# Head of a two-layer transformer kernel: constants behind the first rows of x, shorter row scales, late stores, key rows by Pool

**Profile.** How to read it: one execution, slowest core, us unless ns; L and a number is a source line. 1 busy time by engine, 2 the same in 40 slices (tenths; PEclk the granted TensorE clock), 3 DMA queues, 4 the chain that set the end, 5 groups by cost and what they waited for, 6 DMA issues and landing times. The chain is left out here.

```text
span 3264.1 us, 52462 instructions
## 1 busy us (share of the span) xinstructions
PE 3086.6 (95%) x18776; PEld 2470.0 (76%) x18776; DVE 1298.5 (40%) x2268; ACT 1324.3 (41%) x2317; POOL 938.9 (29%) x746
## 2 busy tenths in 40 slices
PE   7699999887799999999999998999999999999978
PEld 5444444356688888888888887888888888888866
DVE  6677776626322222223222234223222232222258
ACT  4256666631343333433333343433333334333321
POOL 4411111102332332333233332333333333233221
PEclk9789999998899999999999998999999999999989
DMA  4411211000111111111111111111111111111101
GB/s 134 114 26 26 38 26 38 14 1 17 55 36 51 35 45 45 35 35 40 47 39 43 44 35 36 36 35 46 41 39 50 36 35 35 51 35 45 45 20 52
DMA packets 97286, 135.40 MB, mean 41 GB/s; under 512 B 23924, under 2 KB 44148, under 8 KB 97208
## 3 DMA queue, kind: packets, MB, share of 16 engines
q1 hardware_dynamic: 97208, 134.36, 14.3%
HBM read 121.87 MB, written 12.06 MB: 41 GB/s over the span
## 5 line engine op out<-in xcount | busy, mean ns | idle before, releaser
L1443 PE MATMUL bank<-l_xT_hi,l_w_T 128*128 128x512 f32 x3072 | 788.8, 399 | 0.0
L1443 PEld LDWEIGHTS bank<-l_xT_hi,l_w_T 128*128 128x128 f32 x3072 | 556.0, 188 | 104.0
L1373 DVE TENSOR_TENSOR l_sc<-bank,l_mask 128x512 f32<-128x512 f32 x128 | 88.6, 692 | 955.1 <-PE bank L1499 942.0
L1443 PE MATMUL bank<-l_xT_lo,l_w_T 128*128 128x512 f32 x1536 | 412.7, 390 | 0.0
L710 ACT ACTIVATE att_exp<-bank 128x512 f32<-128x512 f32 x576 | 322.5, 597 | 203.1 <-PE bank L803 196.3
L1240 POOL TENSOR_TENSOR l_w_T<-l_w_raw,l_w_T 128x512 fp32r<-128x512 f32 x198 | 255.6, 1292 | 513.2 <-ACT l_w_T L1285 513.1
L748 DVE TENSOR_REDUCE att_max<-bank 128x1 f32<-128x640 f32 (+6 forms) x352 | 345.9, 1025 | 107.3 <-PE bank L788 104.0
L1443 PEld LDWEIGHTS bank<-l_xT_lo,l_w_T 128*128 128x128 f32 x1536 | 288.4, 188 | 63.9
L1443 PE MATMUL bank<-l_o_T,l_y_hi 128*128 128x512 f32 x1024 | 324.1, 393 | 7.3 <-DVE l_y_lo L1345 7.3
L1443 PE MATMUL bank<-l_v_T,l_xT_hi 128*128 128x256 f32 x2048 | 295.0, 285 | 3.4 <-DVE l_xT_lo L1004 3.4
L1314 ACT ACTIVATE l_v<-bank 128x256 f32<-128x256 f32 x256 | 98.1, 383 | 492.6 <-PE bank L1443 492.6
(11 more groups left out here) (222 smaller groups left out, 4584.2 us busy)
## 6 DMA issues: line engine op xcount, KB each, us to landing
l_w_raw<-in_L_attn_qkv_w SPq DMA_DIRECT2D x198, 256.0 KB, 3.2
l_w_raw<-in_L_attn_gate_w SPq DMA_DIRECT2D x66, 256.0 KB, 2.6
l_o_raw<-in_L_attn_out_w SPq DMA_DIRECT2D x33, 512.0 KB, 3.6
query_parts<-att_exp SPq DMA_DIRECT2D x48, 128.0 KB
att_QT<-query_parts SPq DMA_DIRECT2D x16, 384.0 KB, 5.7
X<-in_L_attn_x SPq DMA_DIRECT2D x4, 1024.0 KB, 11.1
att_QT<-query_parts SPq DMA_DIRECT2D x16, 256.0 KB, 5.6
l_mask<-in_decay SPq DMA_DIRECT2D x32, 128.0 KB, 2.1
```

The lines of the kernel that those rows point to most:

```text
L1373: dve.tensor_tensor(sc[:, half(s)].rearrange("p (c n) -> p c n", n=P), ps_a[n % NA][:, :].rearrange("p (c n) -> p c n", n=P), mask[:, h, : ...
L1443: mm = pe.matmul(out, lhs, rhs, start=(n == 0), stop=(n == len(pairs) - 1))
```

**Timings so far.**

- three runs: 3268.4 us median, 3267.42 to 3271.03
- span of the profiled execution: 3264.1 us, 52462 instructions
- PE busy: 3086.6 us, 95% of the span
- DVE, ACT, POOL busy: 1298.5, 1324.3, 938.9 us
- DMA: 135.40 MB, mean 41 GB/s

**Reference program.**

```python
x = x + _L0_attn_ref(_layernorm(x), Wq, Wk, Wv, Wo)      # 32 heads of 16, 8 key heads, rope, causal softmax
x = x + _L0_ffn_ref(_layernorm(x), kernel, bias)
x = x + _L1_attn_ref(_layernorm(x), ...)                 # 32 heads of 128, linear attention with decay
x = x + _L1_ffn_ref(_layernorm(x), ...)                  # 512x512 with a routed low-rank part
```

**Modification.** Four edits, all ahead of the first softmax exponential.

**Constants.** The constants block is gone. SP loads the identity and the mask inside `project_qkv`, behind the first block of x and ahead of the weights; PE waits for both ahead of its first transpose, and DVE makes the two bf16 casts behind `scale(1)`.

**Row scales.** `row_scales` takes the place of `layernorm_scales` and of the offset operation for the four blocks of `project_qkv`: eleven DVE operations instead of fourteen. The first three don't wait for each other; three stand between them and the square root, five behind it instead of six. It has three semaphores for each block of rows. The stage owns 46 semaphores instead of 41. The other layer norms are as they were.

**Stores.** The 15 stores of block 3 (`LATE_ITEMS`) are issued by SP in `softmax_attend`, behind the two weight loads. ACT now waits for all 60 stores ahead of its first exponential, since these write over the staged parts.

**Key rows.** POOL writes -1 into rows 96 to 98 of `KT` at the start of `project_qkv`, behind its memset of `V`; DVE's memset and PE's wait for it are gone.

```diff
+def row_scales(core, tag, stats, tiles):
+    nc = core.nc
+    n = tiles.stop - tiles.start
+    tmp = core.sb(f"rows_tmp_{tag}", [P, 8, n])
+    rstd = core.sb(f"rows_rstd_{tag}", [P, n])
+    offset = core.sb(f"rows_offset_{tag}", [P, n])
+    step = core.sem(f"rows_step_{tag}")
+    root = core.sem(f"rows_root_{tag}")
+    scaled = core.sem(f"rows_scaled_{tag}")
+    me, mo = stats[:, tiles, 1], stats[:, tiles, 4]
+    ve, vo = stats[:, tiles, 2], stats[:, tiles, 5]
+    d, both, v, e, var, std, r, t = (tmp[:, k, :] for k in range(8))
+    def vector(dve):
+        dve.tensor_tensor(d, me, mo, ALU.subtract).then_inc(step, 1)
+        dve.tensor_tensor(both, me, mo, ALU.add).then_inc(step, 1)
+        dve.tensor_tensor(v, ve, vo, ALU.add).then_inc(step, 1)
+        dve.wait_ge(step, 3)
+        dve.scalar_tensor_tensor(e, d, DIM / 4, d, ALU.mult, ALU.mult).then_inc(step, 1)
+        dve.wait_ge(step, 4)
+        dve.tensor_tensor(e, e, v, ALU.add).then_inc(step, 1)
+        dve.wait_ge(step, 5)
+        dve.tensor_scalar(var, e, 1.0 / DIM, EPS, ALU.mult, ALU.add).then_inc(step, 1)
+        dve.wait_ge(root, 1)
+        dve.reciprocal(r, std).then_inc(step, 1)
+        dve.wait_ge(step, 7)
+        dve.tensor_tensor(t, r, r, ALU.mult).then_inc(step, 1)
+        dve.wait_ge(step, 8)
+        dve.scalar_tensor_tensor(t, t, -0.5, var, ALU.mult, ALU.mult).then_inc(step, 1)
+        dve.wait_ge(step, 9)
+        dve.scalar_tensor_tensor(rstd[:, :], t, 1.5, r, ALU.add, ALU.mult).then_inc(step, 1)
+        dve.wait_ge(step, 10)
+        dve.scalar_tensor_tensor(offset[:, :], both, -0.5, rstd[:, :], ALU.mult, ALU.mult).then_inc(scaled, 1)
+    def scalar(act):
+        act.wait_ge(step, 6)
+        nc.scalar.activation(std, var, ACT.Sqrt).then_inc(root, 1)
+    return vector, scalar, scaled, rstd, offset
...
+def store_part(sp, item, part, staged, Q_dram, K_dram, stored):
+    n, m = divmod(item, ITEMS)
+    b, c = divmod(n, SEQ // BLOCK)
+    cols = slice(BLOCK * c, BLOCK * (c + 1))
+    at = HEAD_DIM * part
+    if m < Q_ITEMS:
+        first = HEADS * b + HEADS // 2 * (m // 2)
+        at += HALF_DIM * (m % 2)
+        to = Q_dram[first:first + HEADS // 2, at:at + HALF_DIM, cols]
+    else:
+        to = K_dram[KV_HEADS * b:KV_HEADS * (b + 1), at:at + HEAD_DIM, cols]
+    sp.dma_start(to, staged[:, n % 2, m, part, :]).then_inc(stored[n % 2], 16)
+def staged_tiles(room):
+    flat = room.rearrange("p s j n -> p (s j n)")
+    return flat[:, 0:ITEMS * PARTS * BLOCK].bitcast(BF16).rearrange("p (s m r n) -> p s m r n", s=2, m=ITEMS, r=PARTS)
+LATE_ITEMS = range(ITEMS * (BLOCKS - 1), ITEMS * BLOCKS)
...
-        scales = [layernorm_scales(core, f"qkv{n}", stats, mu, rstd,
-                                   lambda dve, n=n: dve.wait_ge(stats_done, BLOCK_TILES * (n + 1)),
-                                   slice(BLOCK_TILES * n, BLOCK_TILES * (n + 1))) for n in range(BLOCKS)]
+        scales = [row_scales(core, f"qkv{n}", stats, slice(BLOCK_TILES * n, BLOCK_TILES * (n + 1)))
+                  for n in range(BLOCKS)]
...
                 load_x(0)
+                for to, src in zip((ident_f[:, :], mask_f[:, :]), constants):
+                    sp.dma_start(to, src).then_inc(constants_in, 16)
                 for k in range(NT):
...
-                for item in range(ITEMS * BLOCKS):
-                    n, m = divmod(item, ITEMS)
-                    b, c = divmod(n, SEQ // BLOCK)
-                    cols = slice(BLOCK * c, BLOCK * (c + 1))
+                for item in range(LATE_ITEMS.start):
                     for part, ready in enumerate((staged_h, staged_m, staged_l)):
                         sp.wait_ge(ready, item + 1)
-                        at = HEAD_DIM * part
-                        if m < Q_ITEMS:
-                            first = HEADS * b + HEADS // 2 * (m // 2)
-                            at += HALF_DIM * (m % 2)
-                            to = Q_dram[first:first + HEADS // 2, at:at + HALF_DIM, cols]
-                        else:
-                            to = K_dram[KV_HEADS * b:KV_HEADS * (b + 1), at:at + HEAD_DIM, cols]
-                        sp.dma_start(to, stage(item, part)).then_inc(stored[n % 2], 16)
+                        store_part(sp, item, part, staged, Q_dram, K_dram, stored)
                     if item == ITEMS * (BLOCKS // BATCH + 1) - 1:
                         for one in stored[1:]:
                             sp.wait_ge(one, 16 * STORES)
...
             @block.gpsimd
             def _(pool):
                 nc.gpsimd.memset(V[:, :], 1.0).then_inc(v_set, 1)
+                pool.wait_ge(v_set, 1)
+                nc.gpsimd.memset(KT[STACK:ROWS, :, :], -1.0).then_inc(v_set, 1)
+                pool.wait_ge(v_set, 2)
                 for k in range(NT):
...
                 def normalize(t):
-                    act.wait_ge(offset_done, t // BLOCK_TILES + 1)
+                    _, _, scaled, rstd, offset = scales[t // BLOCK_TILES]
+                    k = t % BLOCK_TILES
+                    act.wait_ge(scaled, 1)
                     if t >= 2:
                         act.wait_ge(transposed, t - 1)
-                    nc.scalar.activation(xn[:, t % 2, :], X[:, t, :], ACT.Identity, bias=offset[:, t:t + 1],
-                                         scale=rstd[:, t:t + 1]).then_inc(normed, 1)
+                    nc.scalar.activation(xn[:, t % 2, :], X[:, t, :], ACT.Identity, bias=offset[:, k:k + 1],
+                                         scale=rstd[:, k:k + 1]).then_inc(normed, 1)
...
                 def scale(n):
-                    tiles = slice(BLOCK_TILES * n, BLOCK_TILES * (n + 1))
+                    dve.wait_ge(stats_done, BLOCK_TILES * (n + 1))
                     scales[n][0](dve)
-                    dve.scalar_tensor_tensor(offset[:, tiles], mu[:, tiles], -1.0, rstd[:, tiles], ALU.mult, ALU.mult
-                                             ).then_inc(offset_done, 1)
...
                 scale(1)
+                for to, src in ((ident_b, ident_f), (mask_s, mask_f)):
+                    dve.wait_ge(constants_in, 32)
+                    dve.tensor_copy(to[:, :], src[:, :]).then_inc(constants_cast, 1)
...
+                pe.wait_ge(constants_in, 32)
                 for t in range(BLOCK_TILES):
                     transpose_x(t)
...
                 for n, (weight, _, _) in enumerate(prefetch):
                     sp.dma_start(w_raw[n][:, :, :], weight.rearrange("(c p) n -> p c n", p=P)
                                  ).then_inc(w_in[n], 16)
+                for item in LATE_ITEMS:
+                    for part in range(PARTS):
+                        store_part(sp, item, part, staged_tiles(E), Q_dram, K_dram, stored)
                 for one in stored:
                     sp.wait_ge(one, 16 * STORES * BLOCKS // 2)
...
                     act.wait_ge(w_in[n], 16)
                     for c in range(KC):
                         nc.scalar.copy(w_hi[:, c, :], w_raw[n][:, c, :]).then_inc(w_split, 1)
+                for one in stored:
+                    act.wait_ge(one, 16 * STORES * BLOCKS // 2)
                 for event in ORDER:
...
-                dve.memset(KT[STACK:ROWS, :, :], -1.0).then_inc(ones_set, 1)
...
-                pe.wait_ge(ones_set, 1)
                 for event in ORDER:
...
-        constants_in = core.sem("constants_in")
-        constants_cast = core.sem("constants_cast")
-        with nc.Block() as block:
-            @block.sync
-            def _(sp):
-                for to, name in ((ident_f[:, :], "ident_f"), (masks[:, 0, :], "mask_s")):
-                    sp.dma_start(to, ins[name]).then_inc(constants_in, 16)
-
-            @block.vector
-            def _(dve):
-                dve.wait_ge(constants_in, 32)
-                for to, src in ((ident_b, ident_f[:, :]), (mask_s, masks[:, 0, :])):
-                    dve.tensor_copy(to[:, :], src).then_inc(constants_cast, 1)
-                dve.wait_ge(constants_cast, 2)
         with ExitStack() as layer0:
```

More of the change, by code:

```diff
@@ L168, with project_qkv @@
 ROWS = STACK + MAX_PARTS
-def project_qkv(nc, banks, x_dram, w_dram, tables_dram, sign_dram, X, V, ident_f, Q_dram, K_dram, room, load_group, stored):
+def store_part(sp, item, part, staged, Q_dram, K_dram, stored):
[14 more added lines that the diff above has]
+LATE_ITEMS = range(ITEMS * (BLOCKS - 1), ITEMS * BLOCKS)
+def project_qkv(nc, banks, x_dram, w_dram, tables_dram, sign_dram, constants, X, V, KT, ident_f, ident_b, mask_f, mask_s,
+                Q_dram, K_dram, room, load_group, stored):
     with ExitStack() as ctx:
@@ L216, in project_qkv @@
         staged_l = core.sem("qkv_staged_l")
-        offset_done = core.sem("qkv_offset_done")
         v_kept = core.sem("qkv_v_kept")
```

18 lines of the change are left out of this document (9 added, 9 removed).

**Forecast.** PE was taken as the bound from 181 us on, so the gain lay in its waits before; terms summing to 17.8 us took the median of 3268.4 to 3250.6 us (chance 0.80), range 3246 to 3256, or 3244 to 3257 with rivals.

**Effect.** New time over old: 0.9940, so faster.

Over the runs of one comparison the changed kernel takes 3247.85 us (median; 3247.51 to 3250.20), the kernel before 3269.72 us (3267.42 to 3271.26): a ratio of 0.9940, with an interval of 0.9926 to 0.9954. In a second comparison it is 3250.78 against 3267.37 us, 0.9951 (0.9937 to 0.9965). That is 21.9 and 16.6 us less, with 17.8 forecast; the profiled span falls from 3264.1 to 3246.0, by 18.1.

The account below looks back on a forecast made before the run.

Parts of the forecast that it names:

- constants: At the kernel's start: SP issues the load of x first, at 0.81 instead of 4.30 us; gain 3.49 us, bounds 3.0 and 4.0.
- row scales, block 0: Ahead of PE's first transposes: a shorter DVE chain, with one stall by POOL remaining; gain 0.72 us, bounds 0.6 and 1.7.
- row scales, blocks 2 and 3: At PE's two pauses in the projections: 0.60 us less for each block, gain 1.20 us, bounds 0 and 2.46.
- stores: At the border of projections and softmax: the stage can end at SP's last load, not its last store; gain 11.10 us.
- clears: At the border: five more semaphore clears, 0.08 us apart, cost 0.40 us.
- key rows: At the softmax stage's start: PE no longer waits for DVE's memset; gain 2.68 us, 3.4 if PE leaves the barrier faster.
- table load: Ahead of the first exponential: the exponential's table load now delays PE's third score; loss 0.97 us, bounds 0 and 1.3.
- the prediction's own signs of being wrong: First score after 126 us, a wait for stores at first exponential or maxima DMA, or clock at 0.50 beyond 42 us.
- a longer half clock: Rival, chance 0.03: PE stays at 1.2 GHz far into the scores; gain used up after 39 us, 3278 us at 60.
- An earlier full clock: Rival, chance 0.07: the first scores run at 2.4 GHz after PE's shorter pause, at most 5.3 us more gain; 3245.3 us.
- The loads that take the place of the stores: Rival, chance 0.06: PE's first score matmul waits for the last of 18 loads, 7.5 us come back; 3258.1 us.
- the border doesn't move: Rival, chance 0.04: something other than SP holds the projection stage, so the 11.10 us are not had; 3261.7 us.

Follow-up runs that it names:

- e3: The changed kernel with the constants in a block of their own ahead of everything, as before; 3251.52 us, 0.9948 of the kernel before.
- e5: The changed kernel with the row scales of before and their tiles in SBUF; 3248.71 us, 0.9943 of the kernel before.
- e8: The changed kernel with 128 unused bytes per partition ahead of the normalized and turned x, no instruction changed; 3250.98 us, 0.9945.
- the repeat: The changed kernel as it is, profiled and timed a second time; 3250.78 us, 0.9951 of the kernel before.
- e2: The changed kernel with block 3's 15 stores issued in the projection stage again, without ACT's wait for them; 3258.28 us, 0.9969.
- e4: The changed kernel with DVE writing the -1 key rows at the softmax stage's start again, PE waiting; 3251.46 us, 0.9949.
- b2: The changed kernel with early table load, 128 bytes, late first weight cast, clears inside softmax, and 50 transposes behind the last projection matmul; 3242.28 us, 0.9921.
- e6: The changed kernel with 24 transposes of the identity on PE ahead of the first real ones; 3251.00 us, 0.9951.

**Why the prediction was right, point by point.**

| term | predicted | measured |
|---|---|---|
| constants | 3.49 | 3.55 at the statistics; 3.59 at the transposes, 3.17 at the first score by e3 |
| row scales, block 0 | 0.72 | 4.45 - 3.55 = 0.90; 1.06 by e5 |
| row scales, blocks 2 and 3 | 1.20 | 2.46 - 0.35 = 2.11 less pause, 1.5 with the old spacing of the matmuls (e8) |
| spacing of the matmuls | not seen | -1.2 |
| clock in the front | not seen | -0.7 (first twelve matmuls 4.87 us, 4.13 before); -0.15 in the repeat (4.28) |
| PE's last matmul to SP's last load | 0 | 5.14 - 4.58 = 0.56 |
| stores | 11.10 | 11.08 (e2) |
| SP's way out of the stage | not seen | 0.34 |
| clears | -0.40 | -0.35 |
| key rows | 2.68 | 3.20 (e4) |
| table load | -0.97 | -1.9 |
| sum | 17.8 | 18.1 by the spans; 21.9 and 16.6 by the medians |

The large steps hold: the three mechanisms, x first, SP's stores and DVE's write at the border, each measured alone, give what their rows said. The path at the border adds up: 5.14 at SP's last load, 11.10 for the stores, 7.66 - 4.47 = 3.19 behind it are the 19.43 us at PE's first score, predicted 18.8. Of the 0.5 us that the key rows gave beyond their 2.68, PE leaving the barrier sooner than DVE is the reason that the prediction's upper bound of 3.4 had named.

That the sum agrees so well is in part luck. What the prediction did not see or took too small costs 2.8 us (spacing 1.2, clock 0.7, table load 0.9), and what came out larger than forecast gives 2.6 (row scales 1.1, the way from PE's last matmul, at 107.56 instead of 112.14 us, to SP's last load 0.6, the border 0.9).

*Row scales.* The unchained step was taken from the casts (0.14) and is 0.08. In block 0 the stall didn't go away, as taken, but it moved to the fifth operation behind the root, not the fourth. At blocks 2 and 3 the chain got 0.88 us shorter behind the held operation, not 0.60, and the pauses shrank further for a reason that costs as much elsewhere: PE came later to them.

*"PE has no pause behind the second until 112.53, so all this reaches the border."* The size held, 5.14 us at SP's last load against 5.41 forecast, but not by that way: the border doesn't follow PE's last matmul. It follows SP's 18 loads, the first of which goes out 2.1 us behind the issue of block 2's last store in every profile here. From there the first fourteen take 8.3 us everywhere, and the three ahead of the last 0.9 to 2.9 us each against 0.3 to 0.8 of the others, at a DMA share of 1.00 (114.1 to 119.9 us before). All 18 took 14.1 to 15.3 us, and this scatter swallows gains below 1 us: the repeat began them 0.67 us earlier and ended them 0.18 later. Larger shifts pass whole: 3.03 us at the first load are 3.17 at the first score in e3, and 2.13 are 2.30 in e5.

*Table load.* The direct delay was right (the first exponential 38.15 instead of 36.81 us behind the first score, and no drain behind the load), but its effect on the clock was not in the sum. The prediction's estimate from the drain that the Trainium skill's page gives (ScalarE: Activation LUTs, What ACT_TABLE_LOAD costs) would have made 2.3 us of it. The load at 156.52 and the exponential at 157.81 leave no room for a drain, and the 1.9 us come by the delay (1.1) and by the clock (0.8). The 1.4 us that the range's slow side took from that page show in no run.

*Full DMA engines.* The prediction put the slow issues of the stores down to full engines, at a share of 0.72. In the stores' own stretch (119.9 to 131.4 us before) it was 0.69, and most of the 15 took about 0.6 us, none less than 0.57, which alone makes 8.6 of the 11.1 us. Beside the scores, at 0.90, single ones took up to 2.87.

One of the prediction's own signs of being wrong came true: the clock stayed at 0.50 for 44.5 us behind PE's first score, longer than 42. So the rival of a longer half clock is there, but for 3 us, not the 39 that would use up the gain. An earlier full clock did not come: the first 40 us of scores ran at 0.50 as before, all but 2 us of them even where the clock was held up to them (b2). The loads that take the place of the stores: no, PE's row names only the barrier. That the border doesn't move: e2 speaks against it.

The time was 2.8 us below the forecast in one comparison and 0.2 above it in the other. The 4.3 us that were left between span and median are no constant of this kernel: the profiled execution's own time lies 1.7 to 1.9 us above its span in every profile since, so the profile before would have come from an execution some 2.5 us quicker than the median. That the two spans agree with the forecast is then partly chance too. The range's quick end, 3246, lies 1 us below what its terms give (3250.6 - 3.5 = 3247.1).

**What to carry to other kernels.**

Read a stage's border from the engine that ends last, and then from what the border itself does: the DMA issues (11.1 us), the one write that only DVE did (3.2 us) and the block of clears (3.9 us) were each worth more than all the work on the row scales (2.3 us at the first score, e5). A hole in PE's work while its clock was low was paid again by the clock here (0.8 us of the 1.9), so bring table loads and the like into idle time with an operation of no use. And when a trimmed tile makes matmuls slower that nobody touched, look at where the operands lie now.

**What the runs showed of the hardware that was not expected.**

**128 bytes of SBUF address** change the step of 512-column matmuls at full clock from 0.228 to 0.233 us, with all else equal (e8). With 128 bytes ahead of the normalized x it is 0.228, with 192 (e5) 0.229, with none 0.233; which operand does it stays open.

**The same instructions differ by 5 us.** From the 337th of DVE's maxima (598.38 us in the changed kernel) to the 379th, in the second layer's routing, every kernel here is alike, and it takes 2628.0 to 2633.0 us in their profiles. The difference lies in short stretches at half clock, 600 to 700 and 3140 to 3180 us; the changed kernel (2628.7 us) first, then e3 (2632.8):

```profile
600.00:700.00 100.00, 84.95 (x518) 40.36 (x517) 29.85 (x44) 47.57 (x89) 11.09 (x18) 0.91 0.00 1
3140.00:3180.00 40.00, 33.41 (x194) 27.48 (x193) 30.60 (x107) 9.53 (x24) 10.27 (x8) 0.91 0.04 14
```

```profile
600.00:700.00 100.00, 85.01 (x500) 38.07 (x501) 29.02 (x42) 49.08 (x91) 11.72 (x19) 0.86 0.00 1
3140.00:3180.00 40.00, 32.66 (x180) 27.37 (x178) 28.44 (x96) 11.03 (x26) 9.02 (x7) 0.79 0.07 21
```

So an edit of 1 or 2 us can't be judged by the time of a few runs of this kernel, and the sign of a median's difference says little.

**The clock column ahead of the first change of the clock** reads 1.00 (7 to 12 us of e6; 12 to 20 of the changed kernel), though eight transposes there take 1.94 us in the changed kernel and 1.36 in e6 behind the rise: that early the length of the matmuls tells the clock, not the column.
